# The opening of a LoRA-adapted block: x in one transfer, weights in pairs, and a longer warm-up

**Trace summary.** How to read it: one execution, slowest core, us unless ns; L and a number is a source line. 1 busy time by engine, 2 the same in 40 slices (tenths; PEclk the granted TensorE clock), 3 DMA queues, 4 the chain that set the end, 5 groups by cost and what they waited for, 6 DMA issues and landing times.

```text
span 245.2 us, 3483 instructions; the slowest of 8 cores (240.2 to 245.2 us)
## 1 busy us (share of the span) xinstructions
PE 229.9 (94%) x1352; PEld 203.4 (83%) x1352; DVE 161.4 (66%) x253; ACT 128.9 (53%) x213; POOL 19.8 (8%) x34
## 2 busy tenths in 40 slices
PE   7179999999999999999999999999999999999980
PEld 6168889888888888988888988888988888888970
DVE  1346899579866677657888657866856565565223
ACT  3345665468755567545777547755744433333010
POOL 8220110004410100000200000000000000000000
PEclk9659999999999999999999999999999999999996
DMA  5999665535995565453596544544574445600005
GB/s 79 203 297 333 204 228 193 195 151 193 289 314 215 174 234 184 183 180 108 190 291 229 182 168 138 179 174 170 187 262 171 174 171 179 242 11 0 0 0 174
DMA packets 8768, 44.43 MB, mean 181 GB/s; under 512 B 1104, under 2 KB 2016, under 8 KB 4528
## 3 DMA queue, kind: packets, MB, share of 16 engines
q1 hardware_dynamic: 7632, 40.37, 48.8%
q0 software_dynamic: 1120, 3.84, 5.4%
HBM read 43.16 MB, written 1.05 MB: 180 GB/s over the span
## 4 chain that ended last, share of the span: by engine, by line
PE 86%; DMA 4%; SPq 4%; DVE 2%; ACT 1%; issue 0%; DVEq 0%
PE acc L776 82%; DMA raw<-in_weights 4%; PE proj L776 4%; SPq L265 2%; SPq L261 1%; DVE res L769 1%; DVE b_first L548 1%; ACT whi L342 0%; DVE wlo L539 0%; ACT rows_hi L342 0%; DVEq L111 0%; DVE r L631 0%; DVE r_uv L631 0%; DVE rows_sum L627 0%
## 5 line engine op out<-in xcount | busy, mean ns | idle before, releaser
L776 PE MATMUL acc<-x_both,whi 128*128 128x512 f32 (+1 forms) x424 | 147.5, 390 | 6.9 <-DVE x_both L539 6.9
L776 PE MATMUL acc<-x_both,wlo 128*128 128x256 f32 x408 | 115.3, 283 | 0.0
L539 DVE TENSOR_TENSOR wlo<-raw,whi 128x1024 fp32r<-128x1024 f32 (+2 forms) x76 | 88.7, 1167 | 29.3 <-ACT whi L342 29.3
L776 PEld LDWEIGHTS acc<-x_both,whi 128*128 128x128 f32 x424 | 79.6, 190 | 22.4 <-issue 7.7
L342 ACT ACTIVATE whi<-raw 128x1024 fp32r<-128x1024 f32 (+2 forms) x76 | 76.5, 1007 | 18.4 <-PE acc L776 13.4
L776 PEld LDWEIGHTS acc<-x_both,wlo 128*128 128x128 f32 x408 | 78.3, 192 | 1.3
L776 PE MATMUL acc<-act_both,whi 128*128 128x512 f32 (+1 forms) x189 | 59.6, 370 | 0.0
L776 PE MATMUL acc<-act_both,wlo 128*128 128x256 f32 x168 | 47.0, 280 | 0.0
L776 PEld LDWEIGHTS acc<-act_both,whi 128*128 128x128 f32 x189 | 34.1, 188 | 5.8
L776 PEld LDWEIGHTS acc<-act_both,wlo 128*128 128x128 f32 x168 | 31.7, 189 | 0.1
L342 ACT ACTIVATE x_both<-res 128x256 fp32r<-128x256 f32 (+2 forms) x20 | 9.2, 461 | 38.5 <-DVE res L654 16.7
(11 more groups left out here) (109 smaller groups left out, 137.4 us busy)
## 6 DMA issues: line engine op xcount, KB each, us to landing
raw<-in_weights SPq DMA_DIRECT2D x33, 1024.0 KB, 6.1
raw<-in_weights SPq DMA_DIRECT2D x4, 512.0 KB, 8.5
out_y<-res SPq DMA_DIRECT2D x3, 256.0 KB, 3.3
raw<-in_weights SPq DMA_DIRECT2D x4, 128.0 KB, 8.1
res<-in_x SPq DMA_DIRECT2D x2, 256.0 KB, 7.8
raw<-in_weights SPq DMA_DIRECT2D x2, 256.0 KB, 8.9
raw<-in_last_weights SPq DMA_DIRECT2D x1, 512.0 KB, 3.5
res<-in_x SPq DMA_DIRECT2D x1, 384.0 KB, 10.0
```

The source lines that it names most:

```text
L539: return nc.vector.tensor_tensor(dst, src, hi.bitcast(F32), ALU.subtract)
L776: return pe.matmul(dst, stationary, moving, start=start, stop=stop)
```

**Starting point.**

| | before |
|---|---|
| median of 3 runs | 247.28 us (245.83 to 247.34) |
| the profiled execution | 246.98 us, its slowest core's span 245.2 us |
| spans of the 8 cores | 240.2 to 245.2 us |
| mean granted clock of the slowest core | 0.97 |
| TensorE matmul busy | 229.9 us, 94% of the span |
| VectorE / ScalarE / GpSimd busy | 66% / 53% / 8% |
| data moved by DMA | 44.43 MB, mean 181 GB/s |
| a weight pair of 1024 KB, issue to landing | 6.1 us (median) |

**Reference program.**

```python
# layer 0: a linear layer with a LoRA, e0 = ids of this batch row
x = x + x @ W.T + b + (x @ lora_As[e0]) @ lora_Bs[e0] * 2.0
# layer 1: gated MLP, LoRA (scale 0.5) on each of its three products
gate = x @ W_gate.T + lora(x, A_gate[e1], B_gate[e1])
up   = x @ W_up.T   + lora(x, A_up[e1],   B_up[e1])
act  = silu(gate) * up
x = x + act @ W_down.T + lora(act, A_down[e1], B_down[e1])
# layers 2 and 3: low-rank products alone
x = x + (x @ L2_B[e2].T) @ L2_A[e2].T
x = x + (x @ L3_B[e3].T) @ L3_A[e3].T
```

**Patch.** x is loaded in one transfer, ahead of every weight, and split in three parts. The first weights are no longer loaded in pieces of a half or a quarter of a unit: all pairs come as whole 1 MB transfers through the same loop, and unit 0 is split in two halves, units 1 to 3 whole. The ids and the bias are loaded from ScalarE's queue in place of GpSimd's. Units 4 and 5 are split ahead of the first evictions, with the rows of the LoRA term between them, and the remaining units stand behind the evictions at the places of `UNIT_AT`. Rows 4 and 5 of layer 0 gather in `proj[2]` and `proj[3]`, so that only rows 6 and 7 wait for a bank; GpSimd's later gathers wait for other counts. The warming matmuls are 60 in place of 18.

```diff
@@ -34,7 +34,6 @@
 N_LOADS = (N_UNITS + 1) // 2
-EARLY = 3
 RAWS = 3
@@ -49,8 +48,8 @@
-X_PARTS = [(0, 1), (1, 3), (3, 5), (5, 8)]
-W_PARTS = [(0, 0, 2), (0, 2, 4), (0, 4, 6), (0, 6, 8), (1, 0, 4), (1, 4, 8), (2, 0, 8), (3, 0, 8)]
+X_PARTS = [(0, 2), (2, 4), (4, 8)]
+W_PARTS = [(0, 0, 4), (0, 4, 8), (1, 0, 8), (2, 0, 8), (3, 0, 8)]
 OUT_PARTS = [(0, 1), (1, 2), (2, 4), (4, 6), (6, 8)]
@@ -95,10 +94,11 @@
 FIRST_ADD = 2
-WARM_UP = 18
+WARM_UP = 60
 WARM_BASE, WARM_STEP = 99, 365
...
 HIDDEN_LAG = 2
+UNIT_AT = {1: 6, 2: 7, 4: 8, 5: 9, 6: 10, 7: 11}
@@ -168,6 +168,7 @@
         proj = [ctx.enter_context(nc.psum_tensor(f"proj{i}", [P, 2 * TB], F32)) for i in range(4)]
+        x1_bank = acc + [proj[2], proj[3], acc[2], acc[3]]
         out_bank = acc + [proj[1]]
@@ -176,8 +177,7 @@
         bias_mask_in = sem("bias_mask_in")
-        x_in = [sem(f"x_in{k}") for k in range(len(X_PARTS))]
-        first_in = [sem(f"first_in{n}") for n in range(len(W_PARTS) + 2)]
+        x_in = sem("x_in")
         raw_in = [sem(f"raw_in{s}") for s in range(RAWS)]
@@ -256,23 +256,8 @@
         def _(sp):
-            def load_x(n):
-                k = slice(*X_PARTS[n])
-                sp.dma_start(res[:, k, :], x[:, k, :]).then_inc(x_in[n], 16)
-
-            for n, (u, a, b) in enumerate(W_PARTS):
-                c = slice(a * P, b * P)
-                sp.dma_start(raw_unit(u)[:, c], weights[u // 2][:, u % 2 * UNIT + a * P:u % 2 * UNIT + b * P]
-                             ).then_inc(first_in[n], 16)
-                if n == 0:
-                    load_x(0)
-                if n + 1 < len(X_PARTS):
-                    load_x(n + 1)
-            sp.wait_ge(x_split, len(X_PARTS))
-            for u in range(2 * EARLY - 2, 2 * EARLY):
-                sp.dma_start(raw_unit(u), weights[u // 2][:, u % 2 * UNIT:(u % 2 + 1) * UNIT]
-                             ).then_inc(first_in[len(W_PARTS) + u % 2], 16)
-            for q in range(EARLY, N_LOADS):
+            sp.dma_start(res[:], x).then_inc(x_in, 16)
+            for q in range(N_LOADS):
                 s = q % RAWS
@@ -304,9 +289,6 @@
                                allow_small_or_imprecise_dtypes=True).then_inc(warm_made, 1)
-            pool.dma_start(ids_rule_sb[:], ids_rule).then_inc(ids_in, 16)
-            pool.dma_start(bias_mask_sb[:], bias_mask).then_inc(bias_mask_in, 16)
-
             nc.gpsimd.memset(bgu_rule[:, 0, :], BGU_PARTS).then_inc(bgu_ruled, 1)
@@ -316,11 +298,12 @@
             gather(G_B0, b_raw[0:GRP], b0)
+            pool.wait_ge(split_done, split_count(4))
             gather(G_AGU, agu_raw[:], agu)
-            pool.wait_ge(split_done, split_count(4))
+            pool.wait_ge(x1_split, 1)
             pool.wait_ge(rows_known, 2)
             gather_bgu(0)
-            pool.wait_ge(x1_split, 2)
+            pool.wait_ge(x1_split, 4)
             gather(G_AD, ad_raw[:], ad)
@@ -408,10 +391,7 @@
                 s, q = (u // 2) % RAWS, u // 2
-                if q < EARLY:
-                    act.wait_ge(first_in[len(W_PARTS) + u % 2], 16)
-                else:
-                    act.wait_ge(raw_in[s], 16 * (q // RAWS))
+                act.wait_ge(raw_in[s], 16 * (q // RAWS + 1))
                 if u == U_DT:
@@ -424,7 +404,7 @@
                 c = slice(a * P, b * P)
-                act.wait_ge(first_in[n], 16)
+                act.wait_ge(raw_in[u // 2], 16)
                 rounded(whi[:, u, c], raw_unit(u)[:, c]).then_inc(hi_done, 1)
@@ -478,31 +458,32 @@
+            act.dma_start(ids_rule_sb[:], ids_rule).then_inc(ids_in, 16)
+            act.dma_start(bias_mask_sb[:], bias_mask).then_inc(bias_mask_in, 16)
             act.wait_ge(warm_set, 1)
...
                 k = slice(*X_PARTS[n])
-                act.wait_ge(x_in[n], 16)
+                act.wait_ge(x_in, 16)
                 rounded(xhi[:, k, :], res[:, k, :]).then_inc(x_hi, 1)
+            for n in range(len(X_PARTS)):
+                first_x_hi(n)
             for n in range(len(W_PARTS)):
                 first_hi(n)
-                if n == 0:
-                    first_x_hi(0)
-                if n + 1 < len(X_PARTS):
-                    first_x_hi(n + 1)
                 if W_PARTS[n][0] == 2:
...
             b0_hi()
+            unit_hi(RING)
             round_rows(t0, T_0)
+            unit_hi(RING + 1)
             for m in range(KH):
-                if m < KH - 1:
-                    unit_hi(m + RING)
-                if m == 3:
+                x1_round(m)
+                if m == 5:
                     agu_hi()
-                x1_round(m)
-            unit_hi(KH - 1 + RING)
+                if m in UNIT_AT:
+                    unit_hi(UNIT_AT[m])
             bgu_hi(0)
@@ -634,11 +615,11 @@
                 done = x1_part if m in WIDE else x1_done
-                nc.vector.scalar_tensor_tensor(res[:, m, :], acc[m % 4][:, 0:TB], bias_sb[:, m:m + 1], res[:, m, :],
+                nc.vector.scalar_tensor_tensor(res[:, m, :], x1_bank[m][:, 0:TB], bias_sb[:, m:m + 1], res[:, m, :],
                                                ALU.add, ALU.add).then_inc(done, 1)
...
                     dve.wait_ge(x1_part, m + 1)
-                    nc.vector.tensor_tensor(res[:, m, :], acc[m % 4][:, TB:2 * TB], res[:, m, :], ALU.add
+                    nc.vector.tensor_tensor(res[:, m, :], x1_bank[m][:, TB:2 * TB], res[:, m, :], ALU.add
                                             ).then_inc(x1_done, 1)
@@ -704,29 +685,28 @@
+            find_rows()
+            for n in range(len(X_PARTS)):
+                first_x_lo(n)
             for n in range(len(W_PARTS)):
                 first_lo(n)
-                if n == 0:
-                    first_x_lo(0)
-                    find_rows()
-                if n + 1 < len(X_PARTS):
-                    first_x_lo(n + 1)
                 if W_PARTS[n][0] == 2:
...
             b0_lo()
+            unit_lo(RING)
             sum_rows(t0, T_0)
...
             rows_of(r0, rows_sum).then_inc(rows_ready, 1)
+            unit_lo(RING + 1)
             for m in range(KH):
                 x1(m)
-                if m < KH - 1:
-                    unit_lo(m + RING)
-                if m == 3:
+                x1_low(m)
+                if m == 5:
                     agu_lo()
-                x1_low(m)
-            unit_lo(KH - 1 + RING)
+                if m in UNIT_AT:
+                    unit_lo(UNIT_AT[m])
             bgu_lo(0)
@@ -805,13 +785,13 @@
             def add_b0(m):
-                mm(bank(m), b_first[:, tile(m)], r0[:], stop=True).then_inc(group_done, 1)
+                mm(x1_bank[m][:, 0:TB], b_first[:, tile(m)], r0[:], stop=True).then_inc(group_done, 1)
...
             for m in range(KH):
-                if m >= 4:
+                if m >= KH - 2:
                     pe.wait_ge(x1_done, m - 3)
@@ -821,9 +801,9 @@
                     if m in WIDE:
-                        wide(acc[m % 4][:], m, k, x_both[:, k], k == 0)
+                        wide(x1_bank[m][:], m, k, x_both[:, k], k == 0)
                     else:
-                        thrice(bank(m), m, k, xhi[:, k, :], xlo[:, k, :], k == 0)
+                        thrice(x1_bank[m][:, 0:TB], m, k, xhi[:, k, :], xlo[:, k, :], k == 0)
                 if m == 1:
@@ -863,6 +843,7 @@
             pe.wait_ge(factor_done, F_AGU)
+            pe.wait_ge(x1_done, 2)
             for k in range(KH):
```

**Forecast.** TensorE, busy 94% of the span, was taken as the bound, so its start and clock counted: 15.3 - 12.8 = 2.5 us, with some tenths for an evener start 3.1 us, giving 244.2 us, range 241 to 248.

**After the run.** Change in run time: +2.8%.

| | before | after |
|---|---|---|
| time | 245.71 to 247.34 us (4 executions) | 253.55 us (1 execution) |
| ratio | | 1.028, 95% interval 1.020 to 1.036 |
| span of the slowest core, profiled execution | 245.2 us | 251.8 us |
| spans of the 8 cores | 240.2 to 245.2 us | 249.8 to 251.8 us |
| TensorE matmul busy | 229.9 us | 237.7 us |

The change makes the kernel slower by 2.8%.

The account below looks back on a forecast made before the run.

Parts of the forecast that it names:

- the equivalent of 15.3 us: TensorE before: its stream, with 7.5 us of work ahead of 22.78 us, equals one starting at 15.3 us without waits.
- the earlier splits remove waits that TensorE did not have here; I give them nothing: Layer 0 rows: the extra banks and earlier splits were credited with no gain, as TensorE did not wait there.
- The half clock: TensorE's opening, slower case: clock fallen before products from 14.8 us, 3 us at half clock costing 1.3 us or more.
- The gain of the opening: TensorE's start: 15.3 - 12.8 = 2.5 us, with an evener start across the cores 3.1 us.
- The landing of x and the first pair: Opening loads: 2.1 MB in at 13.5 us at the old rates, put at 11.5 us with whole 8 KB rows.
- should just hold: TensorE's clock after the warm-up: ends near 10.3 us, gate fell about 3 us after idling, so full clock just holds.
- The start of the products: TensorE's opening: landing at 11.5 us plus 1.3 us to round and subtract four tiles gives 12.8 us.
- The warm-up's end: TensorE's warming matmuls: grows from 4.0 us to about 4 + 42 x 0.12 = 9 us, ending near 10.3 us.
- The forecast's slow case: Opening: data at 13.5 us, products from 14.8 us, half clock, gathers colliding with pairs: about 249 us; chance of slower 0.12.
- the slow opening: First loads, 96 GB/s to 9.5 us: 8 KB rows in two issues, not ten of 1 to 3 KB, should lift it.

**Why the prediction was wrong.**

The forecast was 244.2 us, faster by 3.1 us, with a range of 241 to 248 us, and all of the gain was to come from products that start at 12.8 us in place of the equivalent of 15.3 us. The time was 253.55 us.

**The step that failed is "the earlier splits remove waits that TensorE did not have here; I give them nothing".** A new order of rounding and subtraction in the rows of layer 0 was taken as harmless since TensorE did not wait there before. It was the main cause of the outcome: with the kernel before and this order alone, the time was 253.8 and 254.1 us, as with the whole change (the kernel before took 246.4 us beside it); with the whole change and only the unit's rounding and subtraction put back ahead of the row's rounding, it was 247.4 to 248.5 us, ratio 1.006 to the kernel before. So the place of the unit within its row makes about 6 of the 7 us.

How it works: layer 0 has eight rows, and in each VectorE makes two additions, ScalarE rounds their result and VectorE subtracts; between them both engines split the next unit of weights in the same way. ScalarE and VectorE take their work in the order in which it is written. Before, ScalarE rounded the next unit (1.05 us) first and then waited for VectorE's two additions of the row; VectorE subtracted that unit (1.2 us) while ScalarE rounded the row (0.4 us). So VectorE always had work, and a row cost it 2.32 us, less than TensorE's 2.9 us. After, ScalarE first waits for the additions (idle 2.14 us), then rounds row and unit, and VectorE waits 0.48 and 0.53 us for each. A row with a unit costs 3.52 us, more than TensorE's 2.9 us, and six of the eight rows carry one, so what is split for the next layer comes later and later, until TensorE is through with layer 0 at 41.97 us and sits idle for 3.06 us. The rule in the Trainium skill, page "Perfetto Trace Analysis", section "Tensor Engine Instruction (MATMUL, LD_WEIGHTS)", that ScalarE and VectorE are strict first-in-first-out queues agrees with these traces: in the changed kernel the rounding of weight unit 7 began at 34.74 us, right behind the round of a row that had waited 2.14 us, though its pair was in by 31.2 us (unit 6 of it was rounded then) and its slot was free since the products of row 3 ended near 30 us.

The trace of the kernel before could have told it. VectorE was busy for 13.93 of the 14.53 us from 25.97 to 40.5 us; an engine that full, 0.6 us per row under TensorE's pace, has no room for two hand-overs of 0.5 us in each row. That TensorE did not wait said nothing of the margin.

**The half clock was priced in the wrong place.** The forecast feared it in the opening. It fell there too, and took back what the earlier start had won; what made the kernel slower came behind the 3.06 us wait: clock 0.50 from 45 to 51 us, at a price of about 3.1 us, as much as the wait itself. The Trainium skill, page "TensorE: Matmul & The Clock Gate", section "What's actually happening", states two levels, 1.2 GHz after idle time and 2.4 GHz after sustained work; the windows agree, with 1.00 and 0.50 and values between only in stretches in which it changed.

**The gain of the opening, 2.5 to 3.1 us, did not come.** With the new opening alone (and the two banks) the time was 246.4 to 247.5 us, ratio 1.001. Two terms were mis-sized:
- The landing of x and the first pair. The forecast had 11.5 us. In the changed kernel ScalarE began the first weight tiles at 11.1 to 12.8 us over the cores; with the new opening alone it did so at 11.2 us in the fastest core and at 13.4 us in the slowest, and the slowest sets the time. The rate rose as forecast (206 in place of 96 GB/s up to 9.5 us), but a rate is not a landing: in the changed kernel's slowest core 206 GB/s x 9.5 us + 289 GB/s x 2.5 us = 2.7 MB had been moved when the weight tiles were begun at 12.0 us, 0.6 MB more than x and the pair. The next pairs are issued at once behind the first, so it is likely that they share the engines with it; no run held them back.
- The clock, which "should just hold" and was put at nothing. In the changed kernel's slowest core it was at 0.50 from 14.4 to 16.4 us, though TensorE had been idle for only 2.09 us, and the first sixteen pairs of products lasted 7.28 in place of 5.6 us: 1.7 of the 1.9 us that the start at 13.42 us had won. With the new opening alone it held where products began at 12.6 us, and in the core that began at 14.84 us it was at 0.58 from 15 to 18 us, with 7.26 against 5.75 us for the same pairs.

**What was near.** The start of the products was forecast at 12.8 us and came at 12.5 to 14.2 us over the cores, 13.42 us in the slowest. The warm-up's end was forecast at 10.3 us and came at 11.34 us there, as the 42 more matmuls took 0.14 us each and not 0.12 us. TensorE waited for no bank in either kernel, and for no late gather of agu, bgu or ad. The forecast's slow case, about 249 us, was on the right side by the wrong cause: it blamed the landing and the clock in the opening, and with the opening alone the kernel was no slower.

**What to carry to other kernels.**

Where two engines hand work to each other for every row, write the work that waits for nothing ahead of the work that waits for the other engine; put behind it, the same instructions cost 3.52 in place of 2.32 us per row. Before reordering the queue of an engine off the critical path, compare its time per row with that of the engine it feeds: here a margin of 0.6 us per row was used up by two hand-overs of 0.5 us. And when a late operand is named as the cause of a wait, move it alone: with the agu factor, which the 3.06 us wait was put down to, split two rows earlier, the kernel took 254.0 to 254.5 us, and TensorE waited 1.16 and 2.89 us for the weight units behind it.

**What the runs showed of the hardware.**

An idle time of 2 to 3 us of TensorE was in some cores followed by half clock and in others not. Behind 60 warming matmuls the core that idled 2.84 us kept 1.00 over the following stretch, and one that idled 2.04 us fell to 0.56 (both with the new opening alone); the 60 matmuls had taken 8.84 us in the first and 10.08 us in the second. 96 warming matmuls held the clock at 1.00 in all eight cores.

The 96 took 13.0 to 14.4 us, 0.14 to 0.15 us each on average, and the average mixes two paces: in one core seven began in the 1.58 us up to 3.00 us, 0.22 us each, and the last 22 took 0.12 us each, as a product of the same width does in the stream. The 18 of the kernel before took 4.00 us, 0.22 us each, all at the first pace. The row of the granted clock shows 1.00 in that first stretch too; why, no run shows.

The load of x in whole rows of 8 KB and the pair behind it ran at 270, 245 and 309 GB/s in the windows 3 to 5, 5 to 7 and 7 to 9 us of the slowest core, where the ten small transfers had moved 75, 73 and 135 GB/s in the slowest core and 136, 169 and 325 GB/s in the fastest. From 3 to 5 us the DMA engines of the two slowest cores were busy for much the same share, 0.83 and 0.82. So in these traces the slow opening went with the small rows or the many issues, as forecast; which of the two was not tried.
